# Slot tiles of 124 rows, a padded packed product, token numbers in a ring of their own, and w1 and w2 loaded at separate places

**Profile.** How to read it: one execution, slowest core, us unless ns; L and a number is a source line. 1 busy time by engine, 2 the same in 40 slices (tenths; PEclk the granted TensorE clock), 3 DMA queues, 4 the chain that set the end, 5 groups by cost and what they waited for, 6 DMA issues and landing times. The chain is left out here.

```text
span 1429.9 us, 20127 instructions
## 1 busy us (share of the span) xinstructions
PE 1364.4 (95%) x6200; PEld 1108.9 (78%) x6200; DVE 1183.2 (83%) x1747; ACT 955.3 (67%) x930; POOL 570.8 (40%) x359
## 2 busy tenths in 40 slices
PE   8999999999999999999999999999999997888983
PEld 6888888888888888888888888888888776666662
DVE  6999989889889899898898998988988955756664
ACT  5776776767667667767676677676766656665661
POOL 0001236145163262350541623614416556556555
PEclk9999999999999999999999999999999999899987
DMA  9999999999999999999999999999999852222210
GB/s 335 359 393 408 406 388 363 379 373 358 371 367 364 366 372 374 358 370 376 366 367 366 370 364 371 366 375 364 366 369 373 301 172 71 69 71 59 60 33 3
DMA packets 92140, 440.99 MB, mean 308 GB/s; under 512 B 22610, under 2 KB 27873, under 8 KB 92098
## 3 DMA queue, kind: packets, MB, share of 16 engines
q1 hardware_dynamic: 68505, 417.98, 78.0%
q0 software_dynamic: 17632, 12.24, 3.1%
q10 hardware_dynamic: 5960, 10.24, 2.2%
HBM read 427.92 MB, written 23.50 MB: 316 GB/s over the span
## 5 line engine op out<-in xcount | busy, mean ns | idle before, releaser
L672 DVE TENSOR_TENSOR a_lo<-raw,a_hi 128x2000 fp32r<-128x2000 f32 (+1 forms) x400 | 869.1, 2189 | 109.2 <-ACT a_hi L483 103.1
L483 ACT CAST a_hi<-raw 128x2000 fp32r<-128x2000 f32 (+1 forms) x400 | 724.4, 1825 | 296.2 <-PE bank L1079 183.9
L1077 PE MATMUL bank<-a_hi,h_hi 128*128 128x500 f32 x1560 | 623.7, 400 | 0.0
L1079 PE MATMUL bank<-a_hi,h_lo 128*128 128x500 f32 x1560 | 606.8, 389 | 0.0
L1088 PE MATMUL bank<-a_lo,h_hi 128*128 128x500 f32 x1560 | 418.5, 389 | 0.0
L1077 PEld LDWEIGHTS bank<-a_hi,h_hi 128*128 128x128 f32 x1560 | 294.0, 188 | 66.0 <-issue 9.4
L1079 PEld LDWEIGHTS bank<-a_hi,h_lo 128*128 128x128 f32 x1560 | 294.6, 189 | 59.9 <-issue 4.4
L1088 PEld LDWEIGHTS bank<-a_lo,h_hi 128*128 128x128 f32 x1560 | 293.5, 188 | 59.4
L973 POOL TENSOR_TENSOR late<-ve,neghalf 125x4 f32<-125x4 f32 x20 | 55.3, 2765 | 596.2 <-DVE ve L689 596.1
L981 POOL DMA_INDIRECT records<-late,slot x80 | 174.6, 2183 | 22.9 <-issue 22.9
L1045 POOL DMA_INDIRECT out<-raw x128 | 130.1, 1016 | 106.4 <-DVE raw L936 70.1
(11 more groups left out here) (126 smaller groups left out, 873.0 us busy)
## 6 DMA issues: line engine op xcount, KB each, us to landing
raw<-adj_m SPq DMA_DIRECT2D x380, 1000.0 KB, 6.1
raw<-adj_m SPq DMA_DIRECT2D x20, 500.0 KB
raw<-records SPq DMA_DIRECT2D x32, 202.1 KB
xT<-x_t ACTq DMA_DIRECT2D x20, 250.0 KB
late<-items_t SPq DMA_DIRECT2D x19, 256.0 KB, 4.7
xb<-x ACTq DMA_DIRECT2D x20, 224.0 KB
raw<-w SPq DMA_DIRECT2D x8, 258.5 KB
raw<-w SPq DMA_DIRECT2D x8, 256.0 KB
```

The source lines that it names most:

```text
L483: last = nc.scalar.copy(a_hi[:, g % HI_RING, 0:m], raw[:, g % RAW, 0:m])
L672: last = v.tensor_tensor(a_lo[:, g % RAW, 0:m], raw[:, g % RAW, 0:m], a_hi[:, g % HI_RING, 0:m].bitcast(F32), ALU.subtract)
L1077: nc.tensor.matmul(acc[q][:, 0:BLOCK], h_hi[:, k * HID:(k + 1) * HID], a, start=(k == 0), stop=False)
L1079: last = nc.tensor.matmul(acc[q][:, 0:BLOCK], h_lo[:, k * HID:(k + 1) * HID], a, start=False, stop=False)
```

**Timings so far.**

| what | value |
| --- | --- |
| time, median of 3 runs | 1422.55 us (1422.31 to 1427.97) |
| time of the profiled execution | 1432.02 us |
| span of the profiled execution | 1429.9 us, mean granted clock 0.977 |
| 0 to 1180 us: TensorE busy, DMA share, granted clock | 1168.25 us, 0.97, 1.00 |
| 1290 to 1320 us: TensorE, VectorE, ScalarE, GpSimd busy, granted clock | 26.28, 19.89, 17.90, 18.27 us, 0.94 |
| packed product (L1095), 20 times, and a full product (L1088) | 496 ns median, 389 ns mean |
| four transposes of a unit into slots (L1179), and back (L1214), at full clock | 0.56 us, 0.60 us |

**Computes.**

```python
x = x + gnn(layernorm(x))            # x 10000x128
x = x + ffn(layernorm(x))

def gnn(u):                          # adj 10000x10000, float32
    h = item_feat @ W_item.T + b_item
    b = u @ W_user.T + b_user
    return relu(adj @ h + b)

def ffn(x):                          # 8 experts, one per token, capacity C = 1563
    probs = softmax(x @ gate_w + gate_b)
    idx, prb = argmax(probs), max(probs)
    pos = place of the token among those of its expert, in order
    kept = pos < C
    buf[idx, pos] = x (where kept)
    hmid = relu(buf[e] @ w1[e] + b1[e])      # 128 -> 512
    ybuf = hmid @ w2[e] + b2[e]              # 512 -> 128
    return nan_to_num(ybuf[idx, pos] * prb * kept)
```

**Modification.** A slot tile has 124 rows instead of 98, and an expert has 13 tiles in units of 4, 3, 3 and 3 tiles (1612 slots instead of 1568). The packed product takes all 128 rows, with zeros set in the unused rows of its weights. VectorE copies each unit's token numbers to a ring of four (`tokq`), the stores read them there, and a record load no longer waits for stores. w1 of an expert is loaded ahead of the first records of the expert before it; w2 comes after the second records of its own expert. The ring `yT` grows from 2 to 4, the lag of the transposes back from 4 steps to 5, and the first two loop bodies are written out instead of one. The order of the experts is computed from another constant.

```diff
...
-SLOT_P = 98
-UNIT = 4 * SLOT_P
-UNITS_E = -(-CAP // UNIT)
-SLOTS_E = UNITS_E * UNIT
+SLOT_P = 124
+UNIT_TILES = (4, 3, 3, 3)
+UNITS_E = len(UNIT_TILES)
+UNIT_AT = [sum(UNIT_TILES[:k]) * SLOT_P for k in range(UNITS_E + 1)]
+UNIT = max(UNIT_TILES) * SLOT_P
+SLOTS_E = UNIT_AT[-1]
+assert SLOTS_E >= CAP and UNIT <= 512
 SLOTS = EXPERTS * SLOTS_E
 UNITS = EXPERTS * UNITS_E
-RUN = 14
+RUN = 13
 RUNS = SLOTS_E // RUN
 EDGE = EXPERTS * RUN
 assert SLOTS_E % RUN == 0 and max(RUNS, EDGE) <= TP
 BODY = 2 * UNITS_E
-LAG_IN, LAG_MID, LAG_Y, LAG_OUT = 1, 2, 3, 4
-YRING = 4
+LAG_IN, LAG_MID, LAG_Y, LAG_OUT = 1, 2, 3, 5
+YRING = YT_RING = 4
+HM_RING = 2
 REC = 132
 C_GATE, C_RSTD, C_NB, C_TOK = 128, 129, 130, 131
 NO_TOKEN = 16384
-assert COUNTED * BLOCK > EXPERTS * EARLY * UNIT
+assert COUNTED * BLOCK > EXPERTS * UNIT_AT[EARLY]
...
+        tokq = tail(SLOT_P, YRING, 4)
...
-            for k in range(EARLY, BODY):
-                step(0, k, k)
-            with eng.Fori(1, UNITS // BODY) as i:
+            for s in range(EARLY, 2 * BODY):
+                step(s // BODY, s % BODY, s)
+            with eng.Fori(2, UNITS // BODY) as i:
...
+                sp.wait_ge(set_up, 6)
...
-            def load_weights(r):
+            def load_w1(r):
                 w1_e = w1[bass.ds(expert[r], 1), :, :].rearrange("o p n -> (o p) n")
+                if r >= 2:
+                    sp.wait_ge(w1_lo_ready, r - 1)
+                sp.dma_start(wb1[:, r % 2, :], w1_e).then_inc(w1_loaded[r % 2], 16)
+
+            def load_w2(r):
                 w2_e = w2[bass.ds(expert[r], 1), :, :].rearrange("o p n -> (o p) n")
                 if r >= 2:
                     sp.wait_ge(yT_ready, (r - 1) * UNITS_E)
-                sp.dma_start(wb1[:, r % 2, :], w1_e).then_inc(weights_loaded[r % 2], 16)
-                sp.dma_start(wb2[:, r % 2, :], w2_e).then_inc(weights_loaded[r % 2], 16)
+                sp.dma_start(wb2[:, r % 2, :], w2_e).then_inc(w2_loaded[r % 2], 16)
 
             def load_rec(n):
-                at = expert[n // UNITS_E] * (SLOTS_E // 4) + n % UNITS_E * SLOT_P
+                at, t = expert[n // UNITS_E] * SLOTS_E + UNIT_AT[n % UNITS_E], tiles(n)
                 if n >= BODY:
                     sp.wait_ge(yout_ready, n - BODY + 1)
-                    sp.wait_ge(sent[n % YRING], (n - BODY) // YRING * 64 + 64)
                 if n < EARLY:
                     sp.wait_ge(scattered[0], ALL_OF_17)
                     sp.wait_ge(scattered[1], ALL_OF_17 - TILES * 16)
...
                 elif n == BODY:
                     for q in range(2):
                         sp.wait_ge(scattered[q], ALL_LANDED)
-                sp.dma_start(recq[:, n % BODY, :, :].rearrange("p j c -> p (j c)"),
-                             rec_units[bass.ds(at, SLOT_P), :]).then_inc(recq_loaded[n % BODY], 16)
+                sp.dma_start(recq[:, n % BODY, 0:t, :].rearrange("p j c -> p (j c)"),
+                             rec_d[bass.ds(at, t * SLOT_P), :].rearrange("(p j) c -> p (j c)", j=t)
+                             ).then_inc(recq_loaded[n % BODY], 16)
 
             def store_last_x1():
 
...
                              rec[:, 1, :, 0:HID]).then_inc(stored, 16)
 
             sp.wait_ge(lo_used, (BLOCKS - 1) * GROUPS + RAW + weight_slots)
-            load_weights(0)
+            load_w1(0)
+            load_w2(0)
             sp.wait_ge(lo_used, (BLOCKS - 1) * GROUPS + RAW + early_slots)
             for n in range(UNITS):
                 if n == EARLY:
-                    load_weights(1)
+                    load_w1(1)
+                    load_w2(1)
                 if n == 4:
                     store_last_x1()
-                if n >= BODY and n % UNITS_E == 2:
-                    load_weights(n // UNITS_E)
+                if n >= UNITS_E and n % UNITS_E == 0 and n // UNITS_E + 1 < EXPERTS:
+                    load_w1(n // UNITS_E + 1)
                 load_rec(n)
+                if n >= BODY and n % UNITS_E == 1:
+                    load_w2(n // UNITS_E)
             sp.wait_ge(passed_on[0], BLOCKS // 2 * TILES * 16)
             sp.wait_ge(passed_on[1], (BLOCKS // 2 - 1) * TILES * 16)
             sp.wait_ge(stored, 16)
             for k in range(YRING):
-                sp.wait_ge(sent[k], UNITS // YRING * 64)
+                sp.wait_ge(sent[k], UNITS // YRING * (tiles(k) * 16))
...
-                act.wait_ge(weights_loaded[k // UNITS_E], (i + 1) * 32)
+                act.wait_ge(w1_loaded[k // UNITS_E], (i + 1) * 16)
...
             def take_mid(i, k):
                 n = i * BODY + k
-                if not isinstance(i, int) or n >= 2:
-                    act.wait_ge(y_done, n - 1)
+                act.wait_ge(w2_loaded[k // UNITS_E % 2], (i + k // BODY + 1) * 16)
+                if not isinstance(i, int) or n >= HM_RING:
+                    act.wait_ge(y_done, n - HM_RING + 1)
+                m = tiles(k) * SLOT_P
                 for f in range(FC):
                     act.wait_ge(mid_done, n * FC + f + 1)
-                    nc.scalar.activation(hm[:, k % 2, f, :], ps_mid[f][:, 0:UNIT], ACT.Relu,
+                    nc.scalar.activation(hm[:, k % HM_RING, f, 0:m], ps_mid[f][:, 0:m], ACT.Relu,
                                          bias=bias_of(k, f)).then_inc(hm_ready, 1)
 
             def take_y(i, k):
                 n = i * BODY + k
                 act.wait_ge(y_done, n + 1)
-                if not isinstance(i, int) or n >= 2:
-                    act.wait_ge(y_turned, n - 1)
-                nc.scalar.activation(yT[:, k % 2, :], ps_y[:, 0:UNIT], ACT.Identity,
+                if not isinstance(i, int) or n >= YT_RING:
+                    act.wait_ge(y_turned, n - YT_RING + 1)
+                m = tiles(k) * SLOT_P
+                nc.scalar.activation(yT[:, k % YT_RING, 0:m], ps_y[:, 0:m], ACT.Identity,
...
+            for lo, hi in ((32, 64), (64, 128)):
+                v.tensor_scalar(h_hi[lo:hi, FULL * HID:CHUNKS * HID], ident[lo:hi, :], 0.0, None,
+                                ALU.mult).then_inc(set_up, 1)
...
             def gate_and_add(i, k):
                 n, u, r = i * BODY + k, k % YRING, k % BODY
                 fixed = isinstance(i, int)
+                t = tiles(k)
+                d = t * HID
                 dve.wait_ge(y_turned, n + 1)
-                yf = y[:, 0, :]
+                yf, pos, neg, mask = (z[:, 0, 0:d] for z in (y, ypos, yneg, ymask))
+                mask = mask.bitcast(U32)
                 if not fixed or n > 0:
                     dve.wait_ge(yout_ready, n)
-                v.tensor_tensor(yf.rearrange("p (j d) -> p j d", j=4),
-                                ps_out[0:SLOT_P, :].rearrange("p (j d) -> p j d", j=4),
-                                recq[:, r, :, C_GATE:C_GATE + 1].broadcast_to([SLOT_P, 4, HID]),
+                v.tensor_tensor(yf.rearrange("p (j d) -> p j d", j=t),
+                                ps_out[0:SLOT_P, 0:d].rearrange("p (j d) -> p j d", j=t),
+                                recq[:, r, 0:t, C_GATE:C_GATE + 1].broadcast_to([SLOT_P, t, HID]),
                                 ALU.mult).then_inc(y_gated, 1)
                 dve.wait_ge(y_gated, n + 1)
 
-                v.tensor_scalar(ypos[:, 0, :], yf, 0.0, CLIP, ALU.max, ALU.min)
-                v.tensor_scalar(yneg[:, 0, :], yf, 0.0, -CLIP, ALU.min, ALU.max)
-                v.tensor_scalar(ymask[:, 0, :].bitcast(U32), yf, 0.0, 0.0, ALU.mult,
-                                ALU.not_equal).then_inc(y_parts, 1)
+                v.tensor_scalar(pos, yf, 0.0, CLIP, ALU.max, ALU.min)
+                v.tensor_scalar(neg, yf, 0.0, -CLIP, ALU.min, ALU.max)
+                v.tensor_scalar(mask, yf, 0.0, 0.0, ALU.mult, ALU.not_equal).then_inc(y_parts, 1)
                 dve.wait_ge(y_parts, n * 3 + 1)
-                v.tensor_tensor(ypos[:, 0, :], ypos[:, 0, :], yneg[:, 0, :], ALU.add).then_inc(y_parts, 1)
+                v.tensor_tensor(pos, pos, neg, ALU.add).then_inc(y_parts, 1)
                 wait_on_dve(dve, y_parts, n * 3 + 2)
-                v.copy_predicated(yf, ymask[:, 0, :].bitcast(U32), ypos[:, 0, :]).then_inc(y_parts, 1)
+                v.copy_predicated(yf, mask, pos).then_inc(y_parts, 1)
                 dve.wait_ge(y_parts, n * 3 + 3)
                 if not fixed or n >= YRING:
-                    dve.wait_ge(sent[u], (i * (BODY // YRING) + k // YRING) * 64)
-                v.tensor_tensor(yout[:, u, :, :], yf.rearrange("p (j d) -> p j d", j=4), recq[:, r, :, 0:HID],
+                    dve.wait_ge(sent[u], (i * (BODY // YRING) + k // YRING) * (t * 16))
+                v.tensor_scalar(tokq[:, u, 0:t].unsqueeze(2).bitcast(U32), recq[:, r, 0:t, C_TOK:C_TOK + 1].bitcast(U32),
+                                0, None, ALU.add)
+                v.tensor_tensor(yout[:, u, 0:t, :], yf.rearrange("p (j d) -> p j d", j=t), recq[:, r, 0:t, 0:HID],
...
                 pool.wait_ge(yout_ready, n + 1)
-                for j in range(4):
```

(66 more changed lines are left out.)

**Effect.** New time over old: 0.9692, so faster.

| what | before | after |
| --- | --- | --- |
| time, median of 4 runs | 1424.05 us (1422.31 to 1427.97) | 1381.97 us (1380.33 to 1383.21) |
| ratio, 95% interval | | 0.9692 (0.9663 to 0.9721) |
| span of the profiled execution | 1429.9 us | 1381.1 us |
| last packed product starts at | 1167.5 us | 1166.9 us |
| first transposes back of stage two, last store, start to start | 1192.6, 1427.0 us | 1195.2, 1377.6 us |

The kernel is 42.1 us faster (before has one run more here than in the table ahead of its profile). The profiled execution of before took about 8 us more than its median. In the traces stage two alone went from 1427.0 - 1192.6 = 234.4 us to 1377.6 - 1195.2 = 182.4 us; it starts no earlier.

A forecast was written before the change was run, and what follows sets the result against it. The adjacency stream (TensorE and DMA queues near full) bounds the kernel up to 1180 us, then the expert stage with its stalls. Terms -16 - 8 - 2 - 1 + 2 = -25 us give 1398 us, range 1380 to 1412.

The forecast's parts named there:

- the two terms that make it up: Expert stage: stalls in SyncE's queue removed, -16 and -8 us; taller tiles, about +2 us.
- Where the loss lay: Expert stage: 232 us for 31 units that at 5.58 us need 173, so 59 us are stalls and low clock.
- The queue: SyncE's queue, expert stage: record loads waiting for stores hold up the weights; removing this gains 16 us plus 8 us.
- one stall: SyncE's queue stands from 1260.59 to 1277.2 us, then issues w2, which lands in 3.75 us; 16 us counted.
- two unattributed waits: Earlier waits in the chain, 8.83 and 7.29 us, taken as the same kind of stall; half counted, 8 us.
- The weights' own places: SyncE's queue: w1 comes an expert early, w2 waits only for its own place; part of removing the stalls.
- The tiles: Expert units stay equal: 2.8% more slots add 5 us, three fewer tiles per expert save transposes; about +2 us.
- The wait near the end: The 11.89 us wait in the chain just before the last output copy at 1415.49 us stays.
- The stores as the other bound: No such bound forecast; a unit's four stores take 4 x 1.016 us, and one store fewer shortens the end 1 us.
- The packed product: Adjacency stage, up to 1180 us: 496 ns against 389 ns for a full product, 20 times; 2 us at most.
- The rival story: Stalls come with entering and leaving the loop, not the queue; 1432 us, with chance 0.03 given to slower.
- its two terms: Rival's additions: one more stall of about 10 us from written-out bodies and longer lag, and 5 us from extra slots.

**Why the direction and the range were right and the sum was not.**

The forecast was 1398 us (1380 to 1412); the measured time is 1381.97 us, inside the range. The gain was 42 us where 25 were forecast, and the two terms that make it up were both mis-sized.

- **Where the loss lay: right.** The forecast said that stage two ran 59 us longer than its undisturbed units need, and that the change acts there. Stage two became 52 us shorter in the traces, and a unit still takes 5.6 us (5.58 before, 22.45 us for four after).
- **The queue: right in kind, too large.** The forecast took 16 us for one stall in which SyncE's record loads wait for stores ahead of the weights, and 8 us for half of two unattributed waits "of the same kind". With only the store waits put back into the changed kernel it took 1396.1 us, so they are worth 14 us, not 24. The unattributed waits were not of that kind: with the store waits back, none returned.
- **The weights' own places: named as part of the gain, worth nothing.** With w1 and w2 put back together at their old place the kernel took 1381.8 us.
- **The tiles: the step that failed.** The forecast priced the taller tiles at about +2 us, from slots and transposes alone. With 98-slot tiles put back alone the kernel took 1409.3 us: the tiles are worth 27 us, the larger part of the gain. Their arithmetic is not what matters. With stores of 98 or 112 rows, 1.0 us each, what TensorE releases reaches VectorE and ScalarE late, up to 11 us at a time, while GpSimd issues its stores in a row; 93 us of such waits (summed over the engines, so overlapping) stood in the trace of before, and none after. That the rows of a store bring this on is shown from both sides. With 98-slot tiles but stores widened to 124 rows by dropped ones these waits were gone and a unit took 5.6 us; with 124-slot tiles but stores cut to 112 rows they came back (12.4 us of VectorE).
- **What the late releases cost goes with the number of stores.** From the first transposes back to the last, TensorE took 201.6 us with 16 narrow stores an expert (98-slot tiles), 180.2 with 14 (112-slot tiles), 168.1 with 13 (124-slot tiles, stores cut to 112 rows), and 166.2 with the 13 wide ones of the change. Of the 35 us between the first and the last of these 27 are left in the time: the run with 98 slots reaches its first transposes back 6 us earlier (1189.5 us against 1195.2), and its end follows TensorE's last by 3 us less. By these runs fewer stores bring most of the tile's gain and their width about 2 us of it; width alone, with 16 wide stores, gains nothing (1420.9 us against 1409.3). No run changes the number of stores and nothing else. The main cause of the measured gain is therefore the tile of 124 slots, 27 us of 42, which needs 13 stores for an expert instead of 16, without late releases; next to it stand the removed store waits, 14 us.
- **The wait near the end: wrong.** The 11.89 us wait before the last output copy was forecast to stay. It was another unattributed wait for TensorE and is gone.
- **The stores as the other bound: not seen.** Wide stores are dear: 1.39 us against 1.02. They pay because the tile of 124 needs 13 of them for an expert instead of 16. With 16 wide stores an expert the kernel took 1420.9 us, as slow as before.
- **The packed product: right at the end, for another reason.** At most 2 us were forecast, from the 0.1 us by which a product of 48 rows is listed longer; the last packed product starts 0.6 us earlier. But each block of stage one became 0.39 us shorter, 56.24 us instead of 56.63 between packed products, and the 18th comes at 1043.5 us instead of 1048.6. Most of it is a gap: before the product of 48 rows and the load of its weights TensorE's weight loads stood still for 0.36 us, 19 times, and with 128 rows they don't. The last blocks give the gain back: GpSimd waits 18.9 us instead of 13.2 for the DMAs that clear unused slots, now 124 runs of 13 slots an expert instead of 112 of 14. No run undid the padding alone.
- **The rival story: wrong.** It had the stalls come from entering and leaving the loop, for 1432 us (its two terms, 10 and 5 us, on 1422.6 would have made 1438). With the loop, the lag and the ring of before put back the kernel took 1378.5 us.

What holds TensorE's releases back during the narrow stores stays open. The runs show that it goes with the rows of a store. With these the packets of a store change (32 for 98 rows, 80 for 124) and the time that GpSimd spends on it, and no run tells these apart. At one such place in the trace of before TensorE had started later products 3.7 us before VectorE took up the transposes that came ahead of them, which speaks for a late message and not late work; it isn't shown for the others, as the ends of matmuls in the profile are modelled.

**What to carry to other kernels.**

A wait that the profile can't attribute is not to be priced with the nearest explained stall: look at which engine the waiting instruction depends on, and what else was running at each such place, here the rows of GpSimd's stores. When tiles change, price the DMAs that take their shape too, by their number and their size, and not only the arithmetic. And undo the parts: here the places of the weights brought nothing, nor did the lag, ring and written-out bodies together, and two parts carried 41 of the 42 us.

**What was not expected of the hardware.**

- Indirect stores of 124 rows left TensorE's releases on time and those of 98 and 112 rows did not, in every trace here, although the wide store keeps GpSimd busy for longer (1.34 to 1.42 us against 1.01 to 1.03 us).
- The price of a store doesn't follow its rows: 112 rows took as long as 98 (1.01 to 1.03 us), and 124 rows 1.39 in the change.
- Clearing got slower with more, smaller pieces: nine clearing DMAs, eight of them of 124 runs of 6864 bytes, kept GpSimd waiting 18.9 us, and 13.2 us where the eight had 112 runs of 7392 bytes (13.0 to 13.5 us in the four experiments with 112 runs, 18.7 to 23.5 us in the four others). There are also 352 more slots to clear, and no run separates the two.
- A packed product with 128 rows, most of them zeros, is listed with 387 ns against 496 with 48 rows, the weight loads no longer stand still before it (0.36 us), and each block of stage one became 0.39 us shorter.
